# Gate-up weights first and down weights last in GpSimd's order of DMA requests, in a mixture-of-experts stage

### What is the reference?

```python
def s6(u, ...):                       # in the attention part
    def step(h, inp):
        dt_t, B_t, C_t, u_t = inp
        dA = jnp.exp(dt_t[..., None] * A)
        h = dA * h + (dt_t * u_t)[..., None] * B_t[:, None, :]
        y = jnp.einsum('bdn,bn->bd', h, C_t)
        return (h, y)
...
def ffn(x, ...):
    ...
    w, idx = jax.lax.top_k(probs, TOP_K)                     # TOP_K = 8
    ...
    slot = jnp.minimum(pos, CAPACITY)                        # CAPACITY = 512
    buf = jnp.zeros((E, CAPACITY + 1, H), x.dtype).at[e_flat, slot].set(x[tok])
    gu_e = jnp.einsum('ech,ehf->ecf', buf, expert_gate_up_w) # (64, 1024, 1024)
    act = _silu(gu_e[..., :I]) * gu_e[..., I:]
    out_e = jnp.einsum('eci,eih->ech', act, expert_down_w)   # (64, 512, 1024)
    y = out_e[e_flat, slot] * w_flat[:, None]
    ...
```

### What does the change do?

GpSimd's loop over the experts issues its three kinds of requests in another order. Before, one stretch of requests was: down weights of `ex - 1`, gathers of `ex + 1`, gate-up weights of `ex`. After, it is: gate-up weights of `ex`, gathers of `ex + 1`, down weights of `ex - 1`. The same requests are made, into the same buffers and with the same waits; the gathers of expert 1 are moved ahead of the loop.

```diff
             down_done(g)
             g.memset(s_braw[1], 0.0).then_inc(S("zero_pool"), 1)
             g.wait_ge(S("zero_pool"), 4)
+            gather(g, last, 1)
             for ex in range(E):
                 if ex + 1 < E:
-                    gather(g, last, ex + 1)
-                if ex:
-                    load_wg(g, ex)
+                    load_wg(g, ex + 1)
+                if ex + 2 < E:
+                    gather(g, last, ex + 2)
                 if ex >= 2:
                     g.wait_ge(S("ed_pe"), 8 * (ex - 1))
                 src = din["edown_w"][ex]
```

### What did one profiled run look like?

One profiled execution on the slowest core, in us unless ns is written; L12 is line 12 of the kernel. 1 busy time (PEld: TensorE's weight loads), 2 busy tenths in 40 slices (PEclk: granted clock), 3 DMA queues, 4 the chain that ended last, 5 costly groups with the idle time before them and its releaser, 6 DMA issues. The chain is left out here.

```text
span 2963.0 us, 36885 instructions; the slowest of 8 cores (2886.9 to 2963.0 us)
## 1 busy us (share of the span) xinstructions
PE 2022.5 (68%) x13758; PEld 1191.0 (40%) x13821; DVE 2296.6 (78%) x3086; ACT 1749.6 (59%) x2253; POOL 888.4 (30%) x739
## 2 busy tenths in 40 slices
PE   2526766897795556676746676774666676488889
PEld 2313333443343344454534454543544444133333
DVE  4447855777588778888969897896988886588777
ACT  3746831223335577787868787885888776143332
POOL 0014411112105423333314344341334330444423
PEclk8757778999997878888878887887878887699999
DMA  7581179988947988989989989999799997966543
GB/s 193 210 204 25 29 199 135 126 148 121 126 96 148 204 189 198 201 212 194 198 216 195 195 203 186 221 194 214 194 191 196 191 200 181 313 177 198 171 146 113
DMA packets 173177, 522.23 MB, mean 176 GB/s; under 512 B 39508, under 2 KB 44244, under 8 KB 154038
## 3 DMA queue, kind: packets, MB, share of 16 engines
q0 software_dynamic: 80384, 335.29, 61.8%
q1 hardware_dynamic: 82822, 166.76, 17.1%
q10 hardware_dynamic: 9792, 17.83, 1.7%
HBM read 727.06 MB, written 144.97 MB: 294 GB/s over the span
## 5 line engine op out<-in xcount | busy, mean ns | idle before, releaser
L1101 PE MATMUL sco<-ar 128*128 128x0 bf16 (+1 forms) x4096 | 582.5, 306 | 211.4 <-DMA ar<-egu_w 155.0
L1101 PEld LDWEIGHTS sco<-ar 128*128 128x128 bf16 x4096 | 442.5, 110 | 312.4 <-issue 151.1
L734 POOL DMA_INDIRECT ar<-xn_own_d,ar x256 | 471.5, 1842 | 103.4 <-issue 62.4
L1116 PE MATMUL pb<-ar 128*128 128x0 bf16 (+1 forms) x2048 | 343.0, 301 | 57.7 <-ACT ar L1184 34.2
L839 DVE TENSOR_TENSOR ar<-ar 128x1024 f32<-128x1024 f32 x256 | 308.0, 1203 | 81.6 <-ACT ar L773 78.1
L781 ACT ACTIVATE ar<-ar,s_expA 128x1024 f32<-128x1024 f32 x256 | 281.6, 1142 | 106.9 <-DMA ar<-L_d 78.6
L1184 ACT CAST ar<-pb 128x512 bf16<-128x512 f32 x512 | 281.9, 599 | 96.6 <-PE pb L1116 96.0
L856 DVE TENSOR_TENSOR ar<-ar 128x1024 f32<-128x1024 f32 x256 | 311.5, 1217 | 0.5
L864 DVE TENSOR_TENSOR ar<-ar 128x1024 f32<-128x1024 f32 x256 | 311.8, 1218 | 0.0
L765 PE MATMUL pb<-ar,s_sel 96*128 96x512 bf16 x256 | 110.2, 430 | 294.2 <-ACT ar L773 272.0
L852 DVE TENSOR_TENSOR_SCAN ar<-ar,s_cry 128x1024 f32<-128x1024 f32 x128 | 300.0, 2344 | 0.2
(11 more groups left out here) (220 smaller groups left out, 3130.3 us busy)
## 6 DMA issues: line engine op xcount, KB each, us to landing
ar<-egu_w POOLq DMA_DIRECT2D x58, 2048.0 KB
out_all<-ar SPq DMA_DIRECT2D x256, 256.0 KB
ar<-edown_w POOLq DMA_DIRECT2D x58, 1024.0 KB, 13.2
ar<-sgu_w POOLq DMA_DIRECT2D x32, 512.0 KB, 12.2
egu_bf<-egu_w POOLq DMA_DIRECT2D x48, 256.0 KB, 15.0
ar<-egu_bf POOLq DMA_DIRECT2D x6, 2048.0 KB
ar<-tw_bf ACTq DMA_DIRECT2D x36, 256.0 KB
tw_bf<-tail_w POOLq DMA_DIRECT2D x33, 256.0 KB, 16.0
```

The costliest lines, as they stand in the source:

```text
L734: g.indirect_dma_start(s_braw[ex % 2][:, sb, :], None, xn_own_d, IndirectOffsetOnAxis(s_gtT[:, gc:gc + 1], 0), bounds_check=last, oob_is_e ...
L1101: mm = t.matmul(out, s_wg[ex % 2][:, h, m * 512 + ic * 128:m * 512 + (ic + 1) * 128], rows, start=(h == 0), stop=(h == 7))
L1116: mm = t.matmul(out, s_eact[e % 2][:, i, ic * 128:(ic + 1) * 128], cols, start=(i == 0), stop=(i == 3))
```

### What were the times without the change?

| | |
|---|---|
| median of 3 runs | 2987.54 us (2987.19 to 2991.88) |
| the profiled execution | 2964.83 us, span 2963.0 us on its slowest core, 2886.9 to 2963.0 us over the cores |
| TensorE, VectorE, ScalarE, GpSimd busy | 68%, 78%, 59%, 30% of the span |
| GpSimd's DMA queue | 335.29 MB, packets take 61.8% of 16 engines' span |
| gate-up products L1101 | busy 582.5 us, idle ahead of them 211.4 us, of it 155.0 until egu_w landed |
| down products L1116 | busy 343.0 us, idle ahead of them 57.7 us, of it 34.2 until ScalarE's L1184 |
| request of the down weights L982 | GpSimd idle 833.7 us ahead of it until TensorE's L1116 |

### What did the forecast say?

It took the DMA engines, with VectorE also near its limit, to bound the expert stage: 1.0 us per expert, 64 us in all, of which somewhat over half, 38 us, was taken, giving 2950 us, range 2895 to 3000 us.

### Did it help?

Change in run time: -0.91%.

| | before | after |
|---|---|---|
| median | 2989.71 us (2987.19 to 3027.88, 4 runs) | 2959.71 us (2957.59 to 2969.44, 4 runs) |
| ratio | | 0.9909 (95% interval 0.988 to 0.9938) |
| span of the profiled execution, slowest core | 2963.0 us | 2955.8 us |
| TensorE, VectorE, ScalarE, GpSimd busy | 68%, 78%, 59%, 30% | 69%, 78%, 59%, 30% |
| gate-up products: first to last start | 913.5 to 2499.5 us, 1586.0 | 919.2 to 2489.8 us, 1570.6 |

A forecast was written before the change was run, and what follows sets the result against it.

The forecast's parts named there:

- The request leaves some 10 us earlier, and the waits for gate-up weights go: Expert stage: gate-up weights, requested 10.7 us after the down weights, go out earlier; nearly all 155 us of TensorE idle goes.
- The down weights, last now, are sometimes waited for: Expert turns: down weights, requested last, are there in most turns but at times waited for; one reason for taking 38 us.
- the forecast of a slower kernel: Down products of most experts wait for late down weights, about 0.5 us more per turn, some 3020 us; slower: chance 0.23.
- DMA bounds the stage, and leaves room for 64 us: Expert stage: DMA engines, busy 0.96 of 24.8 us, want 23.8 us per expert; 1.0 us each, 64 us in all.
- VectorE is near its limit as well: Expert stage: VectorE with the state scan is busy 22.0 to 22.3 us of an expert's 24.8, leaving little slack.
- The gain is the wait that vanishes: Expert stage: nearly all of TensorE's 155 us idle for gate-up weights goes; less reaches the end, 38 us taken.

### Why was the prediction right, and which of its steps did not hold?

**The time.** 2950 us were forecast, 38 us less than before; 2959.71 us were measured, 27.8 us less than the 2987.54 us before (ratio 0.9909). The main cause: GpSimd's four gathers of rows no longer stand ahead of the request for the next expert's 4 MB of gate-up weights, in a stage of 1.6 ms that on the slowest core is held by the transfers. With the gathers moved behind the gate-up request and the down weights left first the kernel took 0.9925 of the time before (0.9896 to 0.9954), against 0.9909 (0.988 to 0.9938) with the whole change. Where the down weights stand matters little: with the requests in the order gate-up weights, down weights, gathers the kernel took 0.9933 (0.991 to 0.9955).

**The request leaves some 10 us earlier, and the waits for gate-up weights go.** Right: over the turns of the slowest core the request moved up by 8.5 us, and 155.0 us of waiting, 35 times, became none.

**The down weights, last now, are sometimes waited for.** Right in kind. TensorE idles 59.0 us ahead of the down products, 27 times, up to 5.3 us, where such a wait was not seen before. It did not come in most turns, which is what the forecast of a slower kernel needed. The trace names no releaser there; on cores 5 and 6, where it has the landings of the down weights, all 26 such waits end 0.09 us after one.

**DMA bounds the stage, and leaves room for 64 us.** The term held as a bound. DMA engines busy for 0.96 of a turn left 1.0 us of each of 64 turns to be won (the other stretch read, at 0.97, would have given 48 us in all), and 38 us of the 64 were taken. That fraction was a judgement, so its nearness to 27.8 us is in part luck. On the slowest core the DMA share from 1100 to 1500 us went from 0.96 to 1.00 and the expert stage from 1586.0 to 1570.6 us in the profiled pair. The limit itself was tested: with the gate-up weights of experts 8 to 63 all read as bf16, half the bytes, the changed kernel took 0.9712 of the time before (0.9657 to 0.9768), at a share of 0.79. The Trainium skill, HBM Reference, section "Specifications (TRN2)", gives about 358 GB/s for each core where both cores of a pair stream. As an estimate by that page: a turn moves 6 MB of weights in from memory, up to 1 MB of rows, and 1 MB out, 8.4 million bytes, which at 358 GB/s take 23.4 us. The trace agrees as far as it goes, with a median distance of 23.9 us between one gate-up request and the next in the timeline of core 1 (24.5 before) and a DMA share of 0.99 to 1.00.

**VectorE is near its limit as well.** This step failed on the core that sets the time. The prediction read 22.0 to 22.3 us of VectorE in a turn of 24.8 us (its rows give 21.8 to 22.2) as a second wall, the scan having "little slack to give". With two of the scan's operations cut to 64 columns VectorE was busy 124.80 us of 200 in place of 182.73, and the expert stage of the slowest core took 1571.2 us against 1570.6 us uncut. There a busy share of 0.9 was no limit: VectorE's work had been waiting for the turn, not the turn for it. On cores 2 to 7, whose stage is some 73 us shorter, the same cut took another 25 to 33 us off it, so there the step holds in part.

**The gain is the wait that vanishes.** The forecast argued from TensorE's 155 us of idle and took what reaches the end as a part of it. That link does not hold either. With the gathers moved and the down weights still first, 127.2 us of waiting for gate-up weights stayed, and most of the gain was there (0.75% of 0.91%). And in the changed kernel, of the 155 us that vanished, all but 20 came back ahead of the same two kinds of products: the largest parts are 64.6 us more for ScalarE's copy of the rows (39.2 to 103.8), 59.0 us for the down weights, 24.0 us more for ScalarE's evictions. A wait names the load that happens to land last; in a stage held by transfers the total of the loads, and the time in which the queue has too little in it, set the turn. It is the second of these that the new order mends: in the old one only the 1 MB of down weights and the rows fill the queue until the gate-up request, 8.8 us later in the median. Over the 12 us behind the first request of a turn the DMA share was 0.94 on the slowest core before, 0.98 with the gathers alone moved and 1.02 with the whole change, and it rose on all eight cores. How much of the gain this makes up is not shown: a part is given back later in the turn, and the share from 1000 to 2450 us rises only from 0.94 to 0.96.

**What stays open.** What the order is worth where transfers bind less. With half the bytes read, old and new order took 0.9723 and 0.9712 of the time before, but core 1 of the old order ran at a lower granted clock (0.75 against 0.88) in the profiled pair. On cores 4 to 7, with a clock of 0.71 to 0.72 in both, the slowest took 2884.6 to 2895.6 us in the old order and 2874.5 to 2880.3 us in the new (three runs each), so some 0.4% stays. With two of VectorE's scan operations cut short the two orders were 0.5% apart (0.9923 and 0.9875), with overlapping intervals.

**Given back.** At the third change of phase of the scan TensorE stalls for 30.5 us in place of 15.2, until 512 KB operands that SyncE requested have landed. They are used 30.5 and 36.2 us after their requests, where it was 25.7 and 19.8 us. During most of the stall the DMA engines go on with the weights, so it costs, as an estimate from the DMA shares of 5 us windows, some 3.5 us of transfer time and not 15. The Trainium skill, DMA: Bandwidth & Descriptors, section "Issuing engines are not separate DMA queues", says that requests of all engines run on the same 16 DMA engines and interleave; the later landing of SyncE's loads beside a fuller GpSimd queue agrees with that, and no run tested it.

**What the traces account for.** The profiled pair shows 15.4 us of the expert stage on the slowest core (1586.0 to 1570.6), about half of the 27.8 us between the medians. Part of the rest may be no gain of the change: the kernel before took a median of 2976.3 us in 13 runs at another time, 11 us less. On cores 2 to 7 the stage of the pair is 7 to 18 us shorter, and on core 0 it is 3 us longer.

### What carries over to other kernels?

On an engine that both builds gathers and requests large loads, put the largest request ahead of the gathers: four gathers held GpSimd for 6 to 12 us in most turns (median 7.8), and a 4 MB load behind them started that much later. Where the DMA share is 0.95 or more over a stage, don't add up the waits for loads as the possible gain, since moving one load earlier makes another the late one; take the room that the share leaves as the bound (here 0.04 of 1.6 ms, 64 us, of which 28 came) and expect more only from fewer bytes, which gave 2.9% against the kernel before, with the new order in it. To learn whether a busy engine is a limit, make its work smaller and look at the stage, not at the whole kernel, and on more cores than the slowest.

### What did the runs show of the hardware?

- VectorE busy for 0.91 of a stretch (182.73 us of 200) was not the limit of that stretch on the slowest core: with 58 us of it taken away the stage kept its length within 1 us. On cores 2 to 7 the same cut shortened the stage by 25 to 33 us, from 1487 to 1504 us.
- After an idle of TensorE the granted clock was 0.50 of full speed, the lower of its two levels, 1.2 GHz (five windows from 1990 to 2015 us); eight down products that follow a wait of 1.82 us took 3.57 us (clock 0.50 from 1207 to 1210 us), where eight in the middle of a turn take 1.9 us. With the wait moved from the gate-up to the down products, the mean of a down product went from 301 to 314 ns, and that of a gate-up product stayed at 306.
- A gather of 128 rows held GpSimd for 1.0 to 3.9 us (mean 1.84 us, 256 of them in the kernel before), a plain request of 2 MB for 0.6 us.
- Cores 0 and 1 needed 1586 to 1588 us for the stage before, cores 2 to 7 1504 to 1513 us, with the same program and DMA shares of 0.94 to 0.96 on all from 1100 to 1500 us. Why is not shown.
